# Moving VectorE's softmax reciprocals to another place in the head's slot, one slot later

## What was changed

In self and cross attention the reciprocals of a head are taken two slots behind the head's own slot, not one, and stand between the mask's product and the maxima, not behind the maxima. GpSimd's loop uses the same lag, so its multiplication moves by one slot in its own queue, too. The grouped attention had a lag of two and keeps it, and keeps its order on VectorE.

```diff
-    SUM_LAG = 2 if small else 1
+    SUM_LAG = 2
...
                         nc.vector.tensor_tensor(prob[:, t % PROBS, :, :].rearrange("p t n -> p (t n)"), score_bank[t % 2][:, :],
                                                 masks[:, b[1] % mask_bufs, :, :].rearrange("p t n -> p (t n)"),
                                                 ALU.mult).then_inc(s.masked, 1)
+                if multiply or not attend:
+                    for u, ub in unit_at(t, SUM_LAG, b, attend, finish):
+                        reciprocals(u, ub)
                 if attend:
                     mask_and_max(t, b)
-                for u, ub in unit_at(t, SUM_LAG, b, attend, finish):
-                    reciprocals(u, ub)
+                if attend and not multiply:
+                    for u, ub in unit_at(t, SUM_LAG, b, attend, finish):
+                        reciprocals(u, ub)
```

## What the kernel has to compute

```python
def attention(q, k, v, mask):
    scores = jnp.einsum('bhqd,bhkd->bhqk', q, k) / jnp.sqrt(jnp.float32(HD))
    scores = scores * mask - 10000.0 * (1.0 - mask)
    probs = jax.nn.softmax(scores, axis=-1)
    return jnp.einsum('bhqk,bhkd->bhqd', probs, v)
...
x = hidden_states + attention(... ltor_mask) @ w_ao + b_ao
x = x + attention(... cross_mask) @ w_co + b_co
x = x + gelu(layernorm(x) @ w1 + b1) @ w2 + b2
```

## Where the time went without the edit

| what | value |
|---|---|
| median of 3 runs | 1788.62 us (1784.93 to 1789.70) |
| the profiled execution's own time | 1792.36 us |
| its span in the trace | 1790.6 us |
| busy TensorE / VectorE / ScalarE / GpSimd | 1530.0 / 1315.2 / 1073.1 / 662.5 us |
| GpSimd's multiplications in self and cross attention (line 474) | 128 each, 1107 and 1114 ns |
| mask products on VectorE (line 903) in the window 60 to 420 us | 122, mean 677 ns |

### Profiler output for the unedited kernel

How to read it: one execution, slowest core, us unless ns; L and a number is a source line. 1 busy time by engine, 2 the same in 40 slices (tenths; PEclk the granted TensorE clock), 3 DMA queues, 4 the chain that set the end, 5 groups by cost and what they waited for, 6 DMA issues and landing times. The chain is left out here.

```text
span 1790.6 us, 37528 instructions
## 1 busy us (share of the span) xinstructions
PE 1530.0 (85%) x11072; PEld 1287.3 (72%) x11072; DVE 1315.2 (73%) x4126; ACT 1073.1 (60%) x3214; POOL 662.5 (37%) x600
## 2 busy tenths in 40 slices
PE   4889899975888898886399999999489889989986
PEld 4778777755767777774389999999467777767764
DVE  4889888875778887885766666665368877878886
ACT  3667676763666666674533333333278777868784
POOL 0444444440444443442100000000256565656674
PEclk9799999997899999998699999999689998989999
DMA  7222222215333333320500000000422312221220
GB/s 253 71 69 75 71 72 69 74 33 164 88 80 88 88 81 80 88 70 19 189 1 1 1 0 0 0 0 1 126 68 72 84 46 67 75 71 57 78 57 25
DMA packets 121547, 118.77 MB, mean 66 GB/s; under 512 B 26016, under 2 KB 102176, under 8 KB 121376
## 3 DMA queue, kind: packets, MB, share of 16 engines
q1 hardware_dynamic: 121376, 116.82, 23.6%
HBM read 40.19 MB, written 4.19 MB: 25 GB/s over the span
## 5 line engine op out<-in xcount | busy, mean ns | idle before, releaser
L474 POOL TENSOR_TENSOR gqa_prob<-gqa_prob,gqa_inv 128x512 f32<-128x512 f32 x256 | 271.4, 1071 | 209.5 <-DVE gqa_inv L851 208.7
L529 ACT ACTIVATE gqa_prob<-gqa_prob,gqa_neg_max 128x256 f32<-128x256 f32 x512 | 254.8, 501 | 58.0 <-DVE gqa_neg_max L860 57.2
L474 POOL TENSOR_TENSOR cross_prob<-cross_prob,cross_inv 128x512 f32<-128x512 f32 x128 | 142.6, 1114 | 244.3 <-DVE cross_inv L851 244.3
L474 POOL TENSOR_TENSOR self_prob<-self_prob,self_inv 128x512 f32<-128x512 f32 x128 | 141.7, 1107 | 216.3 <-DVE self_inv L851 216.3
L860 DVE CUSTOM_DVE_ANT_0 gqa_prob<-bank,gqa_masks 128x256 f32<-128x256 f32 x512 | 194.2, 416 | 35.0 <-PE bank L625 30.5
L1068 ACT ACTIVATE mlp_ring<-bank,mlp_b_col 128x256 f32<-128x256 f32 x128 | 60.8, 475 | 210.0 <-DVE mlp_hid_lo L1163 120.0
L529 ACT ACTIVATE self_prob<-self_prob,self_neg_max 128x256 f32<-128x256 f32 x256 | 128.2, 504 | 76.1 <-DVE self_neg_max L860 76.0
L636 PE MATMUL bank<-ident,gqa_prob 128*128 128x128 f32 x1024 | 161.1, 282 | 13.6 <-DVE gqa_prob_t L869 7.8
L625 PE MATMUL bank<-gqa_k_stack,gqa_q_stack 96*128 96x256 f32 x512 | 130.9, 339 | 39.6 <-DVE gqa_neg_max L860 32.6
L529 ACT ACTIVATE cross_prob<-cross_prob,cross_neg_max 128x256 f32<-128x256 f32 x256 | 127.9, 503 | 51.4 <-DVE cross_neg_max L860 50.8
L92 PE MATMUL bank<-mlp_xt_hi,mlp_w_hi 128*128 128x256 f32 x512 | 145.8, 285 | 8.1 <-DVE mlp_xt_lo L1197 8.1
(11 more groups left out here) (192 smaller groups left out, 4863.7 us busy)
## 6 DMA issues: line engine op xcount, KB each, us to landing
self_k_stack<-self_part_hi SPq DMA_DIRECT2D x128, 64.0 KB, 2.0
self_q_stack<-self_part_hi SPq DMA_DIRECT2D x128, 64.0 KB, 2.0
cross_q_stack<-cross_part_hi SPq DMA_DIRECT2D x128, 64.0 KB, 2.0
cross_k_stack<-cross_part_hi SPq DMA_DIRECT2D x128, 64.0 KB, 2.0
mlp_ring<-in_L_xattn_w SPq DMA_DIRECT2D x32, 256.0 KB, 4.0
gqa_q_stack<-gqa_part_hi SPq DMA_DIRECT2D x128, 64.0 KB, 2.0
x<-in_x SPq DMA_DIRECT2D x8, 512.0 KB, 7.9
self_k_stack<-self_part_lo SPq DMA_DIRECT2D x64, 64.0 KB, 2.0
```

Source lines behind the costliest of these rows:

```text
L474: nc.gpsimd.tensor_tensor(pr, pr, inv[:, u % PROBS, :].rearrange("p (t a) -> p t a", a=1) .broadcast_to([P, TOK, TOKENS]), ALU.mult).then_ ...
L529: ins = nc.scalar.activation(pr, pr, ACT.Exp, bias=neg_max[:, u % PROBS, h:h + 1], scale=-1.0, accum_out=sums[:, u % PROBS, h:h + 1])
```

## On the chip

Slower: a run takes 7.3% more time than it did.

The changed kernel takes 1920.07 us (median of 4 runs, 1917.78 to 1923.68) against 1787.31 us (1784.93 to 1789.70) before: ratio 1.0733, with a 95% interval of 1.0711 to 1.0756 (the two medians divide to 1.0743). The median before is now that of 4 runs, so it differs a little from the 1788.62 us above. The change costs 132.8 us, or 0.52 us for each of the 256 heads of self and cross attention.

A forecast was written before the change was run, and what follows sets the result against it. TensorE and VectorE were taken to bound the kernel together where the change acts. The terms summed as 1788.6 - 7 + 16 = about 1797 us; the number given was 1796 us, range 1772 to 1820 us.

The forecast's parts named there:

- the sum: For the whole kernel: 1788.6 us before, less 7 us on VectorE, plus 16 us of delayed transposes, about 1797 us.
- a gain of 7 us: On VectorE, 0.08 us less for each of 256 heads, 20 us; about a third kept, some 7 us.
- a loss of 16: On TensorE, transposes delayed 0.5 us at each of 2 spots in 15 or 16 batches: 16 us.
- the reciprocal vanishes in the gap: On VectorE, the reciprocal's cost of about 0.08 us disappears in 0.19 us of idle time between mask's product and maxima.
- Lateness: Between sums and transpose, the reciprocal comes a microsecond later, using all 0.94 us of slack; transposes wait, costing 16 us.
- The two late spots in a batch: In each batch of 16 heads, two places where VectorE lags and the transpose is delayed, 0.5 us each.
- The strongest way to the other side: VectorE stops lagging, reciprocals precede their transposes, most of 20 us is kept: about 1775 us; faster by over 0.3%: 0.32.

## Review

### Why the prediction was wrong

**The main cause, which the prediction does not have, is the hold:** VectorE's maximum of the scores waits for GpSimd. The later reciprocal makes GpSimd's multiplication start 0.04 to 0.05 us ahead of VectorE's first maximum. That maximum has two inputs in SBUF and is held until GpSimd is through: 1.28 us in place of 0.42. Over 256 heads the maxima took 201.6 us more of VectorE, an engine that was already 85% busy in self attention; it went to 93% there, more than any other engine. With the maxima made to read one input from a bank, in both kernels, the same change costs 12.6 us (1766.65 to 1779.21 us) and not 132.8 (1787.31 to 1920.07), so about 120 of the 132.8 us need the hold. That edit also makes TensorE's scores wait for the maxima, 38.1 us in the first of the two kernels and nothing in the second, against 6.9 us for the mask's products in the kernel before. This can hide some of what later probabilities cost. If it hid all of the difference, about 90 us are left for the hold (an estimate from these waits). The Trainium skill's page "SBUF — State Buffer", section "Who interferes with whom", says that a VectorE instruction with two SBUF inputs contends with a GpSimd instruction that reads SBUF. The traces agree: held with two SBUF inputs (1.28 us), 0.42 us with one.

**The step that failed** is the sum, a gain of 7 us and a loss of 16. It took GpSimd's multiplication as something that only moves in time, and asked what that does to the transpose that waits for it; it did not ask what VectorE would be doing in that 1.04 us. So the sum has no term for the maxima, where the runs showed 201.6 us more of VectorE's time and some 90 to 120 us of the kernel's. Before, 62 maxima of the two attentions began within 0.9 us of a multiplication's start, most of them about 0.70 us into it; after, 252 did, nearly all less than 0.06 us into it. Before, 174 of the 256 multiplications ran for a part of their time beside a mask's product, which reads a bank and is not held (0.68 us with GpSimd beside it). The trace before gave the price: a maximum that began 0.70 us into a multiplication took 0.62 us and ended 1.32 us behind GpSimd's start, the mean of the self attention's maxima was 488 ns against 416 for the grouped attention's, which read a bank, and one beside GpSimd's addition of the output bias took 1.47 us. A maximum that starts with the multiplication and ends 1.32 us behind it is 0.9 us longer than its 0.42; for 256 heads that is about 230 us of VectorE's time, an estimate that could have been made from the trace before.

**That the reciprocal vanishes in the gap was right.** It was said to cost 0.08 us behind the maxima and nothing between the product and the maxima. After, the product ends at 229.64 and the maximum starts at 229.84, 0.20 us later with the reciprocal between them, as against 0.19 us of idle time before; and the next product starts together with the reading of the last maximum (234.15 both), where it had come 0.08 us behind it. The 7 us that this was to bring in the end do not show in any run by themselves. The nearest pair is the changed kernel and the kernel before with GpSimd held back to nearly the same place: 1920.07 and 1923.60 us, 3.5 us apart with overlapping ranges, and both with the hold.

**Lateness came out near the forecast as a net cost, in part by luck.** The sum was a net loss of 9 us (1797.6 on 1788.6, though the number given was 1796). With the maxima reading a bank, the change cost 12.6 us. But the terms were not right. The two late spots in a batch were too few: with the maxima reading a bank, the changed order had 80 waits of TensorE's transposes for the multiplication, five in each of the 16 batches, against 15 with the order of before, and these waits rose by 62 us, from 6.4 and 7.3 to 35.7 and 40.3 us. In the trace before, the same comparison made for every head (the product two heads later, the reciprocal and the multiplication, against the start of the head's transpose) finds 134 of 252 heads past due, over eight in a batch. More of each wait came back than was assumed, but part of that is owed to the bank edit: it had brought 38.1 us of waits of the scores for the maxima, which fell away with the later transposes. How steep the cost is further on was not foreseen: with the lag alone, the reciprocal behind the maxima of the slot two later, the maxima were short (463 ns) but the kernel took 1869.98 us, 83 us more than before.

**The strongest way to the other side** (VectorE, freed of 0.08 us a head, stops lagging; about 1775 us) fell as well. Even with the maxima reading a bank, and so without their hold, the change was a loss of 12.6 us.

**That GpSimd's start is enough, without VectorE's new order,** was shown by the kernel before with one wait added, so that GpSimd starts behind the mask's product of the head two later: 1923.60 us, with VectorE's program unchanged and the maxima at 848 ns.

TensorE's clock fell as well. Between 50 and 440 us after, its mean granted clock was 0.90 of full speed (2.4 GHz), against 0.95 between 50 and 400 us before, with TensorE busy 82% of the time and not 89%; its busy time rose from 1530.0 to 1587.8 us for the same 11072 instructions. With the maxima on a bank the busy time was 1520.9 us after the change and 1516.9 without it, so nearly all of the rise comes with the hold. What part of the loss goes through the clock no run separates.

### What to carry to other kernels

Before moving an operation that releases another engine, write down what the releasing engine will be doing while the released one works, and look in the trace for the same pair side by side; a group whose maximum duration is far from its median (here 424 ns and 1507 ns, for the maxima of self attention before) was the sign that a neighbour holds it. Where the traces look like these, work of GpSimd belongs beside VectorE operations that read a bank, not beside those with two SBUF inputs. Filling a gap of 0.19 us can be right in itself and still cost far more, if what is put there is the signal that starts the neighbour.

### What the runs showed of the hardware that was not expected

- The order of starts decides, and a lead of 0.04 us is enough: GpSimd started first in each case shown, kept its 1.04 us, and VectorE's maximum ended 1.32 to 1.33 us behind GpSimd's start, whether it had come 0.05, 0.12 or 0.70 us into it. A slowing by some factor would give an end that depends on the start, so the maximum stood still. It ended 0.28 to 0.29 us behind GpSimd, less than the 0.42 us that it takes alone. The Trainium skill's "SBUF — State Buffer", section "SBUF: two separate sides", states that whichever starts first gets the shared pair for the whole instruction and the other fully blocks. The runs agree, in the other order too: before, a multiplication that began at 48.44 us, 0.17 us into a VectorE instruction with two SBUF inputs (line 742, a normalisation), took 1.46 us and not 1.04.
- GpSimd's multiplication has a mean of 1043 to 1051 ns in the changed kernel, and 1107 and 1114 before. That VectorE's maxima are held is not the reason: with the maxima on a bank it was 1040 ns in the changed order and 1107 and 1112 in the order of before. In the trace before, 48 of the 256 multiplications were longer than 1.08 us, and 47 of them began while VectorE was in a normalisation or in the offsets of the mask (lines 742, 751 and 761).
- Taking one input of the maxima from a bank was a gain on the kernel before, too: 1766.65 us, 1.1% less (ratio 0.9891, 0.9873 to 0.9910), with the maxima at 422 ns. That edit leaves out the factor of the mask on the scores.
